# Cross attention: the query and output products as three fp16 products instead of one fp32 product

### Which function is being tuned?

```python
q = _split_heads(query @ Wq.T + bq)
k = _split_heads(key @ Wk.T + bk)
v = _split_heads(value @ Wv.T + bv)
scores = jnp.einsum('bhqd,bhkd->bhqk', q, k) / math.sqrt(D_K)
attn = jax.nn.softmax(scores, axis=-1)
ctx = jnp.einsum('bhqk,bhkd->bhqd', attn, v)
return ctx @ Wo.T + bo
...
x = x + _L0_xattn_ref(_layernorm(x, axis=-1), ctx_1024, ctx_1024, ...)
```

### What does the change do?

The normed rows, the heads' rows and the two weights are each held as two fp16 tiles, upper (the value rounded to fp16) and lower (the value less the upper). The weights are scaled by WSCALE, and the scale is taken back in the copies out of PSUM. Each product of 256 columns is then three matmuls: upper with upper, and the two mixed ones. ACT's copies out of PSUM write the upper halves; two new DVE operations for each batch, `normed_lower` and `heads_lower`, write the lower halves, and PE waits for them. They stand in DVE's order between `normalise` and `shift(c + 1, 0)`. Two weight splits are added ahead of the loop.

```diff
@@ -1152,7 +1152,8 @@
 
         w_x = sb("w_x", [P, 4, CT, C])
         w_o = sb("w_o", [P, CT, C])
-        w_v2 = [sb("w_v2_" + half, [P, CT, C], FP16) for half in ("upper", "lower")]
+        w_v2, w_q2, w_o2 = [[sb(name + half, [P, CT, C], FP16) for half in ("upper", "lower")]
+                            for name in ("w_v2_", "w_q2_", "w_o2_")]
         own16 = sb("own16", [P, XH])
         own2 = sb("own2", [P, 2])
         xb = sb("xb", [P, 2, CT])
@@ -1175,7 +1176,7 @@
         nmean = [ring(2, "xnmean%d" % k, [P, TT]) for k in range(2)]
         shift_ = [ring(2, "xshift%d" % k, [P, TT]) for k in range(2)]
         xn = [sb("xn_%d" % k, [P, TT, C]) for k in range(2)]
-        xnT = sb("x_xnT", [P, CT, T])
+        xnT = [sb("x_xnT_" + half, [P, CT, T], FP16) for half in ("upper", "lower")]
         q2 = ring(3, "q2", [P, CT, T])
         kT2 = ring(2, "kT2", [P, CT, CTX])
         Kp = ring(3, "Kp", [P, CT, 2, CTX])
@@ -1190,7 +1191,7 @@
         PT2 = ring(3, "PT2", [P, 2 * KB, P], FP16)
         ri2 = sb("ri2", [P, TT, HEADS])
         O2 = sb("O2", [P, TT, C])
-        O2T = sb("O2T", [P, CT, T])
+        O2T = [sb("O2T_" + half, [P, CT, T], FP16) for half in ("upper", "lower")]
         x2 = ring(2, "x2", [P, TT, C])
         hT = ring(2, "hT", [P, CT, T])
         hms = sb("hms", [P, B])
@@ -1228,6 +1229,8 @@
         s_v = signal("value")
         s_xT_ps = [signal("xT_ps_1"), signal("xT_ps_2")]
         s_xT = [signal("xT_1"), signal("xT_2")]
+        s_xTl = signal("xT_1_lower")
+        s_oTl = signal("headsT_lower")
         s_q_ps = signal("query_ps")
         s_q = signal("query")
         s_s = signal("scores", 2)
@@ -1281,11 +1284,11 @@
             elif name == "hT":
                 s_xT[1].wait_ge(eng, r, 1)
             elif name == "xT":
-                s_xT[0].wait_ge(eng, r, 1)
+                s_xTl.wait_ge(eng, r, 1)
             elif name == "q":
                 s_q.wait_ge(eng, r, 1)
             elif name == "OT":
-                s_oT.wait_ge(eng, r, 1)
+                s_oTl.wait_ge(eng, r, 1)
             else:
                 s_x2.wait_ge(eng, r, 1)
 
@@ -1439,11 +1442,14 @@
 
             def queries(r):
                 bank = use("q", r)
-                s_xT[0].wait_ge(pe, r, 1)
+                s_xTl.wait_ge(pe, r, 1)
+                if r == 0:
+                    pe.wait_ge(s_pre_dve.sem, 4)
                 for f in range(CT):
                     for c in range(CT):
-                        m = pe.matmul(bank[:, f * T:(f + 1) * T], w_x[:, 0, c, f * P:(f + 1) * P],
-                                      xnT[:, c, :], start=(c == 0), stop=(c == CT - 1))
+                        for n, (a, b) in enumerate(((0, 0), (0, 1), (1, 0))):
+                            m = pe.matmul(bank[:, f * T:(f + 1) * T], w_q2[a][:, c, f * P:(f + 1) * P],
+                                          xnT[b][:, c, :], start=(c == 0 and n == 0), stop=(c == CT - 1 and n == 2))
                 m.then_inc(s_q_ps.sem, 1)
 
             def scores(r, i):
@@ -1494,11 +1500,14 @@
 
             def output(r):
                 bank = use("y", r)
-                s_oT.wait_ge(pe, r, 1)
+                s_oTl.wait_ge(pe, r, 1)
+                if r == 0:
+                    pe.wait_ge(s_pre_dve.sem, 5)
                 for i in range(TT):
                     for f in range(CT):
-                        m = pe.matmul(bank[:, i * C:(i + 1) * C], O2T[:, f, i * P:(i + 1) * P], w_o[:, f, :],
-                                      start=(f == 0), stop=(f == CT - 1))
+                        for n, (a, b) in enumerate(((0, 0), (0, 1), (1, 0))):
+                            m = pe.matmul(bank[:, i * C:(i + 1) * C], O2T[a][:, f, i * P:(i + 1) * P],
+                                          w_o2[b][:, f, :], start=(f == 0 and n == 0), stop=(f == CT - 1 and n == 2))
                 m.then_inc(s_y_ps.sem, 1)
 
             def period(c, n, cur, p, q):
@@ -1540,7 +1549,8 @@
             for k in range(2):
                 copy(VR[k][0][0:TROWS, :, :, XD], ps[0:TROWS, 2:3, 0:TB].to_broadcast([TROWS, 2, TB]))\
                     .then_inc(s_pre_act.sem, 1)
-            copy(w_v2[0][:, :, :], w_x[:, 2, :, :], WSCALE).then_inc(s_pre_act.sem, 1)
+            for half, source in ((w_v2[0], w_x[:, 2, :, :]), (w_q2[0], w_x[:, 0, :, :]), (w_o2[0], w_o[:, :, :])):
+                copy(half[:, :, :], source, WSCALE).then_inc(s_pre_act.sem, 1)
 
             def context_upper(r):
 
@@ -1613,7 +1623,7 @@
                     s_out[r % 2].wait_ge(act, r // 2, 0)
                 else:
                     s_q_ps.wait_ge(act, r, 0)
-                copy((hT[r % 2] if k else xnT)[:, :, :].rearrange("p a b -> p (a b)"), step_bank("hT" if k else "xT", r))\
+                copy((hT[r % 2] if k else xnT[0])[:, :, :].rearrange("p a b -> p (a b)"), step_bank("hT" if k else "xT", r))\
                     .then_inc(s_xT[k].sem, 1)
 
             def query(r):
@@ -1623,13 +1633,13 @@
                     act.wait_ge(s_pre_dve.sem, 1)
                 for f in range(CT):
                     m = act.activation(q2[r % 3][:, f, :], step_bank("q", r)[:, f * T:(f + 1) * T], ACT.Identity,
-                                       bias=xbq[:, f:f + 1], scale=XD ** -0.5)
+                                       bias=xbq[:, f:f + 1], scale=XD ** -0.5 / WSCALE)
                 m.then_inc(s_q.sem, 1)
 
             def heads_rows(r):
                 s_oT_ps.wait_ge(act, r, 1)
                 s_y_ps.wait_ge(act, r, 0)
-                copy(O2T[:, :, :].rearrange("p a b -> p (a b)"), step_bank("OT", r)).then_inc(s_oT.sem, 1)
+                copy(O2T[0][:, :, :].rearrange("p a b -> p (a b)"), step_bank("OT", r)).then_inc(s_oT.sem, 1)
 
             def weight_upper(n):
 
@@ -1764,9 +1774,10 @@
                 .then_inc(s_pre_dve.sem, 1)
             dve.wait_ge(s_pre_ps.sem, 3)
             dve.tensor_tensor(bias_out[:, :], ps[:, 1, 0:C], xrow[:, 1, :], ALU.add).then_inc(s_pre_dve.sem, 1)
-            dve.wait_ge(s_pre_act.sem, 4)
-            dve.scalar_tensor_tensor(w_v2[1][:, :, :], w_x[:, 2, :, :], WSCALE, w_v2[0][:, :, :], ALU.mult,
-                                     ALU.subtract).then_inc(s_pre_dve.sem, 1)
+            dve.wait_ge(s_pre_act.sem, 6)
+            for (upper, lower), source in ((w_v2, w_x[:, 2, :, :]), (w_q2, w_x[:, 0, :, :]), (w_o2, w_o[:, :, :])):
+                dve.scalar_tensor_tensor(lower[:, :, :], source, WSCALE, upper[:, :, :], ALU.mult, ALU.subtract)\
+                    .then_inc(s_pre_dve.sem, 1)
 
             def statistics(r, k):
                 src = x2[r % 2] if k else x1[r % 5]
@@ -1835,8 +1846,19 @@
                 s_x1b.wait_ge(dve, r, 1)
 
                 s_out[r % 2].wait_ge(dve, r // 2, 0)
-                dve.tensor_tensor(x2[r % 2][:, :, :].rearrange("p a b -> p (a b)"), step_bank("y", r),
-                                  x1[r % 5][:, :, :].rearrange("p a b -> p (a b)"), ALU.add).then_inc(s_x2.sem, 1)
+                dve.scalar_tensor_tensor(x2[r % 2][:, :, :].rearrange("p a b -> p (a b)"), step_bank("y", r),
+                                         1.0 / WSCALE, x1[r % 5][:, :, :].rearrange("p a b -> p (a b)"), ALU.mult,
+                                         ALU.add).then_inc(s_x2.sem, 1)
+
+            def normed_lower(r):
+                s_xT[0].wait_ge(dve, r, 1)
+                dve.tensor_tensor(xnT[1][:, :, :].rearrange("p a b -> p (a b)"), step_bank("xT", r),
+                                  xnT[0][:, :, :].rearrange("p a b -> p (a b)"), ALU.subtract).then_inc(s_xTl.sem, 1)
+
+            def heads_lower(r):
+                s_oT.wait_ge(dve, r, 1)
+                dve.tensor_tensor(O2T[1][:, :, :].rearrange("p a b -> p (a b)"), step_bank("OT", r),
+                                  O2T[0][:, :, :].rearrange("p a b -> p (a b)"), ALU.subtract).then_inc(s_oTl.sem, 1)
 
             def largest(r):
                 s_xn[1].wait_ge(dve, r, 4)
@@ -1892,6 +1914,10 @@
                     shift(cur, 1)
                 if p is not None:
                     normalise(p)
+                if n is not None:
+                    normed_lower(n)
+                if p is not None:
+                    heads_lower(p)
                 if 0 <= c + 1 < B:
                     shift(c + 1, 0)
                 if c == 0:
```

### Where does the old version spend its time?

The page is one execution under the profiler, slowest core; times in us unless marked ns, Lnnn a source line. Parts: engine busy times, 40 slices in busy tenths (PEclk is TensorE's granted clock), DMA queues, the critical chain, the costliest instruction groups (busy, mean ns, idle before and its releaser), DMA issues. The chain is left out here.

```text
span 1884.7 us, 48050 instructions
## 1 busy us (share of the span) xinstructions
PE 1575.2 (84%) x17454; PEld 1208.3 (64%) x17454; DVE 1373.2 (73%) x3320; ACT 1304.4 (69%) x3250; POOL 944.8 (50%) x711
## 2 busy tenths in 40 slices
PE   3899999999999999999999999657888859950049
PEld 2567677677677677677777776446777638840038
DVE  4778778777778778777777777457778646669876
ACT  3677877877877878778778778527788625568443
POOL 0456656666656666566666566425666410014620
PEclk8999999999999999999999999768999869975569
DMA  4498988998988989899888989837666623320434
GB/s 176 103 197 179 186 190 171 196 188 177 188 183 182 193 182 185 187 184 183 186 183 181 195 175 186 166 111 144 148 147 152 128 76 135 134 106 0 167 122 123
DMA packets 636625, 301.28 MB, mean 160 GB/s; under 512 B 579968, under 2 KB 593280, under 8 KB 636032
## 3 DMA queue, kind: packets, MB, share of 16 engines
q1 hardware_dynamic: 636416, 298.51, 71.3%
HBM read 46.49 MB, written 29.36 MB: 40 GB/s over the span
## 5 line engine op out<-in xcount | busy, mean ns | idle before, releaser
L890 POOL TENSOR_TENSOR PH<-Pr,PH 128x896 f16<-128x896 f32 x256 | 483.6, 1889 | 115.7 <-ACT PH L713 115.7
L816 ACT ACTIVATE Pr<-ps,nmax 128x256 f32<-128x256 f32 (+2 forms) x1536 | 453.0, 403 | 113.7 <-DVE nmax L1077 113.1
L646 PE MATMUL ps<-QK 96*128 96x512 f32 (+2 forms) x1536 | 497.0, 440 | 3.5 <-ACT Pr L816 2.2
L871 POOL TENSOR_TENSOR st<-rot 128x512 f32<-128x512 f32 (+1 forms) x208 | 212.0, 1019 | 366.8 <-DVE rot L1000 366.8
L646 PEld LDWEIGHTS ps<-QK 96*128 96x128 f32 x1536 | 213.6, 192 | 96.7 <-issue 86.1
L713 ACT ACTIVATE PH<-Pr 128x896 f16<-128x896 f32 x256 | 243.2, 950 | 27.9 <-DMA PT<-PH 13.0
L1073 DVE TENSOR_REDUCE nmax<-ps 128x2 f32<-128x512 f32 x256 | 174.8, 683 | 62.5 <-PE ps L646 62.5
L674 PE MATMUL ps<-V_upper,PT 128*128 128x33 f16 x2048 | 168.5, 178 | 16.2 <-DMA PT<-PH 16.0
L674 PEld LDWEIGHTS ps<-V_upper,PT 128*128 128x128 f16 x2048 | 162.1, 97 | 24.7 <-issue 19.7
L2105 PE MATMUL ps<-wdT_upper,oq_upper 128*128 128x256 f16 x192 | 53.4, 278 | 142.3 <-DVE oq_lower L2299 142.3
L677 PE MATMUL ps<-V_upper,PT 128*128 128x33 f16 x2048 | 168.3, 178 | 0.0
(11 more groups left out here) (299 smaller groups left out, 4613.2 us busy)
## 6 DMA issues: line engine op xcount, KB each, us to landing
QK<-st SPq DMA_DIRECT2D x768, 104.0 KB, 2.2
u_scratch<-ubuf SPq DMA_DIRECT2D x16, 768.0 KB, 3.5
ubuf<-u_scratch SPq DMA_DIRECT2D x16, 768.0 KB, 4.2
PT<-PH SPq DMA_TRANSPOSE x288, 4.0
xin<-in_x SPq DMA_DIRECT2D x16, 256.0 KB, 3.6
x_residual<-in_x SPq DMA_DIRECT2D x16, 256.0 KB, 3.5
x_scratch<-x_residual SPq DMA_DIRECT2D x16, 256.0 KB, 2.8
x<-x_scratch SPq DMA_DIRECT2D x16, 256.0 KB, 2.9
```

Of the source, the lines that this page charges most:

```text
L646: return pe.matmul(out, left, right, start=start, stop=stop, skip_group_check=True)
L816: m = act.activation(out, src, ACT.Exp, bias=nmax[:, h % 2, c:c + 1])
L871: pool.tensor_tensor(out, first, second, ALU.add).then_inc(s_rot.sem, 1)
L890: pool.tensor_tensor(both[:, 1, :], Pr[:, h % 2, :], both[:, 0, :], ALU.subtract)\
```

### How long did it take before?

| What | us |
|---|---|
| time, median of 3 runs | 1888.22 (1888.04 to 1892.94) |
| the profiled execution, its own time | 1886.46 |
| span of the profiled execution | 1884.7 |
| PE matmul busy in the span | 1575.2 (84%) |
| DVE busy | 1373.2 (73%) |
| ACT busy | 1304.4 (69%) |
| POOL busy | 944.8 (50%) |

### Did it help?

The edit hardly moved the run time (+0.35%).

| | before | after |
|---|---|---|
| time, median of 19 runs, us | 1888.04 | 1894.2 |
| ratio to before | | 1.0035 (1.0026 to 1.0044) |
| the profiled execution, its own time | 1886.46 | 1893.88 |
| its span | 1884.7 | 1892.1 |

A forecast was written before the change was run, and what follows sets the result against it. Cross attention was taken as bound by a loop through several engines, not PE alone. About 12 full-clock periods x 0.85 us, little at lower clock and at most 1.5 us of weight splits gave +10 us: 1898 us, between 1889 and 1907.

The forecast's parts named there:

- The loop through PE, ACT and DVE: Cross attention: these engines together set the period; shorter fp16 products take 0.9 to 1.0 us a period off PE.
- The cost of the second subtraction: Cross attention, full clock: waiting for ACT's heads' rows copy delays tile 0's shift 1.7 us; 0.8 to 0.9 us lost per period.
- My sum: Whole kernel: about 12 full-clock periods x 0.85 us = 10 us, little from low-clock periods, weight splits at most 1.5; together +10.
- The low-clock periods: Cross attention, about four periods at a lower clock: PE ends last and the change costs little.
- the way to the other side: Cross attention: more PE-last periods or more tile 0 slack; gain 0.5 us or more each, about 1880 us; chance of faster 0.08.
- Ahead of the loop: Before cross attention's steady periods: the added weight splits cost at most 1.5 us.
- the first subtraction's wait behind the weight work: Not forecast for the first periods; the first subtraction, about 0.69 us, was to fall into DVE's idle 1.58 us.

### Why was the prediction right in its direction, and wrong in three of its terms?

**The main cause of the outcome.** The kernel became slower by 0.35% (1888.04 to 1894.2 us) mainly because of the first two periods of cross attention. DVE quantises feed-forward weights there, and the subtraction that makes the lower half of the normed rows stands behind that work. PE stood 5.00 and 4.83 us ahead of the queries of batches 0 and 1, and the stretch up to the first full period grew by 6.57 us. With these two batches' queries alone put back to fp32, the time was 1887.08 us, a ratio to the kernel before of 1.0004 (0.999 to 1.0018; the kernel before took 1886.09 us beside it). In the loop behind, gain and cost nearly cancel: 15 periods took 226.11 us before and 227.75 after.

That is the loss by place. By part of the change it reads differently, and both readings hold. The output product alone, with its subtraction, gave the whole loss (1892.79 us against 1886.09, ratio 1.0036, 1.0023 to 1.0049): it costs 6.75 us in the loop. The query product alone cost nothing (1886.68 us, ratio 1.0004, 0.9989 to 1.002): it loses 5.82 us at the start and gains 6.37 in the loop. So the start is the net loss only because the two parts cancel in the loop, and putting back either the output product or the first two queries removes it.

**The loop through PE, ACT and DVE: right.** I said that these engines together set the period (I wrote of four engines and named three; no run shows a fourth in the loop), and that PE would be shorter by 0.9 to 1.0 us. With the two subtractions taken out, the full-clock period fell from 14.55 to 13.62 us, 0.93 less. The fp16 matmuls start 0.11 us apart at full clock, as forecast. The Trainium skill, "TensorE: Matmul & The Clock Gate", section "Back-to-back issue gap", gives N/2.4 + 2.5 ns for the gap from one isolated matmul to the next at full clock, an estimate of 109 ns for 256 columns; the trace agrees.

**The cost of the second subtraction: right in kind, the first term of the wrong size.** I said that it can't start before ACT has copied the heads' rows, and that the shift of tile 0 would be 1.7 us late, with 0.87 us of slack behind it, so 0.8 to 0.9 us a period. Measured: the shift came 7.06 us after that of tile 1 instead of 5.44, so 1.62 late. The full-clock period grew by 0.61 us, from 14.55 to 15.16, so 1.0 us was given back, not 0.87. My sum had twelve such periods at 0.85 us, 10 us; the ten periods that had been under 16 us grew by 5.61 us together. The wait is the larger part of the cost. With both subtractions left out the full-clock period was 13.62 us. With subtractions of 16 columns, which wait as before, it was still 14.64; with the full work, but the second subtraction on an input that was ready, it was 14.11. Each subtraction took 0.69 us. The Trainium skill, "VectorE: DVE Perf Modes", section "The TRN2 errata", gives (N + 151)/0.96 ns for an fp32 `tensor_tensor` add, as exact at 512 and 2048 columns, an estimate of 691 ns for 512 columns and 174 for 16; the rows show 0.69 and 0.17, though one input lies in PSUM here and the output is fp16.

**The low-clock periods: the first failed step.** I said that in them "PE ends last and the change costs little", and the sum had nothing for them. But where PE ends last, a shorter product is a gain, and it is larger than elsewhere: at a granted 0.50 the query product went from 3.57 to 2.51 us, at full clock from 1.84 to about 1.31. The five periods that had taken over 16 us became 3.97 us shorter together, most of them 16.12 us before and 15.16 after. Against the 5.61 us that the other ten lost, the loop gave +1.64 us, where my sum had +10. I had named this effect as the way to the other side, at 0.5 us or more a period, and left it out of the sum.

**Ahead of the loop: the second failed step.** I allowed "at most 1.5 us" for the weight splits and looked no further. The splits were no more than that: with them kept and both subtractions left out, the stretch grew by 0.97 us. What I had at nothing was the first subtraction's wait behind the weight work: of the measured 6.57 us, the fp32 queries of two batches brought 4.92 back, and 1.65 stayed. The subtraction's own work is not the cause: on 16 columns instead of 512, at the same place, it left the stretch 6.14 us longer. I took the engines' order in a steady period for their order in every period; in the diff, `normed_lower` stands behind `weight_values`, the weights' quantising, in the same function. A kernel with the two in the other order was not run.

The misses have opposite signs. The +10 us of the sum were the loop's alone: it had 8.4 us too much there and left out the 6.6 us ahead of the loop. The forecast of 1898 us, with 1889 to 1907 as its range, against 1894.2 measured, was near by luck, as the two cancel. The direction, too, came in the net from another place than the one I had reckoned with.

### What carries over to other kernels?

When a faster matmul needs one more small operation on another engine, ask where that operation stands in its engine's order and what it waits for there: here the work of two such operations, 0.69 us each, cost 0.49 us of a period, and their waits 1.02. Do this for the first periods too, where an engine may hold preparation work that a steady period doesn't have. Put the periods at a lower clock through the sum by themselves; a product that is shorter is worth most in them.

### What did the runs show that I had not expected?

The two halves of the change act in different places. Ahead of the loop they cost 1.80 us (the output product alone) and 5.82 (the query product alone), and 6.57 together. In the loop they cost 6.75 and gained 6.37, and together cost 1.64. Over both stretches that is nearly a sum: 8.00 us from the halves, 8.21 with both. In a single full-clock period it is not. The output product alone made it 15.16 us instead of 14.55, the query product alone 14.36, and both together again 15.16: once the second subtraction sets the period, shorter queries give nothing at full clock.

How much a lower clock costs changed as well. Before the change, a granted clock of 0.89 instead of 1.00 made the period 1.57 us longer; after it, 0.17 us at most. With the output product alone changed, 0.80 made it 2.12 us longer (15.16 to 17.28). That this follows from which engine holds the loop is likely and not shown by a run of its own. The mean clock of a period does not settle it: without the subtractions, periods at a granted 0.87 took 13.68 to 13.86 us, and one at 0.86 took 16.08.

At the start, where PE had just stood for 5.00 us, the fp16 matmuls began 0.21 us apart (1261.43, 1261.64) instead of 0.11, at a granted clock of 0.50, the lower of TensorE's two levels, 1.2 GHz. The same section of the Trainium skill's "TensorE: Matmul & The Clock Gate" gives N/1.2 ns for it, an estimate of 213 ns; the trace agrees.
